# Edge attention of a graph kernel, walked in turns of sixteen chunks instead of sixteen neighbouring tiles

**Profile.** How to read it: one execution, slowest core, us unless ns; L and a number is a source line. 1 busy time by engine, 2 the same in 40 slices (tenths; PEclk the granted TensorE clock), 3 DMA queues, 4 the chain that set the end, 5 groups by cost and what they waited for, 6 DMA issues and landing times. The chain is left out here.

```text
span 9648.4 us, 232525 instructions
## 1 busy us (share of the span) xinstructions
PE 7150.2 (74%) x40035; PEld 5952.9 (62%) x40036; DVE 6435.7 (67%) x24059; ACT 3183.5 (33%) x10758; POOL 5437.2 (56%) x6221
## 2 busy tenths in 40 slices
PE   7789999999778888888865666666656777726774
PEld 5578888888667777777753444444445666626663
DVE  8755555555567777777766555555556777887777
ACT  7533333333144445554421000000000111117874
POOL 4467776666656666666666777777770000005665
PEclk9866666666578888888867777788886777768997
DMA  1043333333242111111123333333334333305553
GB/s 44 15 111 104 105 104 102 104 100 102 67 126 53 51 52 51 50 51 49 48 55 101 112 113 112 113 113 112 113 112 118 104 104 103 104 11 128 145 145 93
DMA packets 1057785, 868.47 MB, mean 90 GB/s; under 512 B 214824, under 2 KB 950424, under 8 KB 1057736
## 3 DMA queue, kind: packets, MB, share of 16 engines
q0 software_dynamic: 179664, 437.87, 14.9%
q1 hardware_dynamic: 643032, 319.49, 12.8%
q10 hardware_dynamic: 235040, 110.58, 4.0%
HBM read 578.04 MB, written 287.84 MB: 90 GB/s over the span
## 5 line engine op out<-in xcount | busy, mean ns | idle before, releaser
L1421 POOL DMA_INDIRECT spmm_rows<-h_table,spmm_index_ring x3136 | 2967.4, 946 | 1472.1 <-issue 885.4
L1492 PE MATMUL bank<-spmm_rows,spmm_hot 128*128 x6660 | 1947.8, 394 | 118.1 <-SPq L1398 77.3
L1766 POOL DMA_INDIRECT kv_sorted<-expand_payload,expand_where_ring x1568 | 1519.0, 969 | 501.0 <-issue 419.7
L1466 DVE TENSOR_TENSOR region_ab<-region_ab,bank 128x128 f32 x3330 | 955.9, 287 | 1210.5 <-PE bank L1492 1165.8
L1787 PE MATMUL bank<-region_ab,expand_hot_t 128*128 x3336 | 1122.7, 495 | 748.7 <-DVE expand_hot_t L1803 747.2
L1492 PEld LDWEIGHTS bank<-spmm_rows,spmm_hot 128*128 128x128 f32 x6660 | 1418.8, 264 | 215.1 <-issue 186.4
L2153 POOL TENSOR_TENSOR mix_mixed<-mix_v_rows,region_ab 128x512 f32<-128x512 f32 x420 | 467.6, 1135 | 1767.1 <-DMA mix_v_rows<-kv_sorted 1470.3
L1819 DVE SCALAR_TENSOR_TENSOR expand_payload<-expand_payload,region_c,bank 128x256 f32 x1668 | 801.7, 481 | 893.8 <-SPq L1731 425.1
L1787 PEld LDWEIGHTS bank<-region_ab,expand_hot_t 128*128 128x128 f32 x3336 | 774.6, 243 | 957.6 <-issue 829.4
L1450 DVE TENSOR_SCALAR spmm_hot<-iota_bf,lo_slots 128x128 f32<-128x128 bf16 x3334 | 1003.8, 301 | 20.1 <-issue 18.9
L1891 PE MATMUL bank<-region_ab,score_hot_t 128*128 x3360 | 691.3, 370 | 159.5 <-issue 79.1
(11 more groups left out here) (341 smaller groups left out, 13560.2 us busy)
## 6 DMA issues: line engine op xcount, KB each, us to landing
score_k_rows<-kv_sorted SPq DMA_DIRECT2D x420, 288.0 KB, 3.0
mix_v_rows<-kv_sorted SPq DMA_DIRECT2D x420, 256.0 KB
spmm_beside_attr_sb<-in_edge_attr_dram ACTq DMA_DIRECT2D x390, 256.0 KB
spmm_rows<-h_table,spmm_index_ring POOLq DMA_INDIRECT x3136
kv_sorted<-expand_payload,expand_where_ring POOLq DMA_INDIRECT x1568
kv_sorted<-spmm_beside_blank SPq DMA_DIRECT2D x1, 15232.0 KB
kv_sorted<-spmm_beside_blank SPq DMA_DIRECT2D x98, 136.0 KB
h_table<-region_ab SPq DMA_DIRECT2D x28, 448.0 KB, 3.0
```

The costliest lines, as they stand in the source:

```text
L1421: nc.gpsimd.indirect_dma_start(rows[:, h * HALF + k, :], None, table, bass.IndirectOffsetOnAxis(ap=index_ring[:, h, k:k + 1], axis=0)).the ...
L1466: nc.vector.tensor_tensor(here, here, sum_bank[k % 2][:, 0:D], ALU.add).then_inc(added, 1)
L1492: nc.tensor.matmul(sum_bank[k % 2][:, 0:D], hot[:, k % HOTS, :], tile_of(rows, place[k % HALF]), start=True, stop=True).then_inc(summed, 1)
L1766: nc.gpsimd.indirect_dma_start(kv_sorted, bass.IndirectOffsetOnAxis(ap=where_ring[:, h, k:k + 1], axis=0), payload[:, h * HALF + k, 0:ROW] ...
```

**Timings so far.**

| | us |
|---|---|
| three runs: median (lowest to highest) | 9643.72 (9641.81 to 9655.95) |
| the profiled execution, its own time | 9650.23 |
| its span, first to last instruction | 9648.4 |
| busy in the span: PE, PEld | 7150.2 (74%), 5952.9 (62%) |
| busy: DVE, ACT, POOL | 6435.7 (67%), 3183.5 (33%), 5437.2 (56%) |
| granted TensorE clock, mean | 0.761 |

**Task.**

```python
q = (x @ q_w.T + q_b).reshape(n, HEADS, HEAD_DIM)          # 8 heads of 16
scores = jnp.einsum('ehd,ehd->eh', q[row], k[col]) / jnp.sqrt(jnp.float32(HEAD_DIM))
scores = scores + edge_emb @ eb_w.T + eb_b
seg_max = jax.ops.segment_max(scores, row, num_segments=n)
exp_scores = jnp.exp(scores - seg_max[row])
seg_sum = jax.ops.segment_sum(exp_scores, row, num_segments=n)
attn = exp_scores / (seg_sum[row] + 1e-10)
out = jax.ops.segment_sum(attn[..., None] * v[col], row, num_segments=n)
x = _layernorm(x + out.reshape(n, HIDDEN) @ out_w.T + out_b, axis=-1)
```

**Modification.** The 16 tiles of a turn are now one of each chunk: turn i has tiles i, 105 + i, 210 + i and so on (`kv_turns`). The scores of a turn are then just the 128 by 128 block that one transpose turns around, and the same holds for the flags and, in the mix, for the weights.

- Score: two turns of `k_rows` buffers instead of one; ACT copies q from PSUM to SBUF (`keep_q`), POOL multiplies it with k, and DVE keeps the one-hots, the sum and the bias. Per turn, PE compares places by three small matmuls (`compare`), turns the scores (`move_scores`) and the flags (`move_breaks`), DVE makes the flags (`flag`), and ACT stores both (`keep_scores`, `keep_breaks`). One copy of the places goes; the other is made in soft.
- Soft: only the scans and the subtraction are left, three quarters of which are DVE's and one quarter POOL's.
- Mix: v is loaded straight into `mixed`, two turns of it, and multiplied in place; per turn, ACT takes the exponentials, PE turns them, ACT copies them beside v. PSUM holds four banks of two tiles instead of eight of one. A third of clearing `sums` goes to POOL.

```diff
+    kv_turns = kv_sorted.rearrange("(p c t) f -> p t c f", p=P, c=CHUNKS)
...
+                def load(i, b, m):
                     for j in range(GROUPS):
-                        need(sp, scored, (i - 1) * GROUPS + j + 1)
-                        need(sp, lows_kept, (i - 1) * GROUPS + j + 1)
-                        sp.dma_start(k_rows[:, j, :, :], kv_tiles[:, bass.ds(i * TURN + j * GROUP, GROUP), 0:PART]).then_inc(k_in[j], 16)
+                        need(sp, scored, (i - 2) * GROUPS + j + 1)
+                        need(sp, lows_kept, (i - 2) * GROUPS + j + 1)
+                        rows = kv_turns[:, bass.ds(i, 1), j * GROUP:(j + 1) * GROUP, 0:PART]
+                        sp.dma_start(k_rows[:, b, j, :, :], rows.rearrange("p a c f -> p (a c) f")).then_inc(k_in[b][j], 16)
...
+                def keep_q(g, b):
+                    act.wait_ge(q_ready, g + 1)
+                    need(act, product, g - 1)
+                    act.copy(q_sb[:, b, :], bank[2 + b][:, :]).then_inc(q_kept, 1)
...
+                        pool.wait_ge(q_kept, n + 1)
+                        need(pool, reduced, n - 1)
+                        g.tensor_tensor(qk[:, j % 2, :].rearrange("p (m d) -> p m d", d=D),
+                                        q_sb[:, j % 2, :].rearrange("p (m d) -> p m d", d=D),
+                                        k_rows[:, b, j, :, 0:D], ALU.mult).then_inc(product, 1)
...
-                        need(pe, product, g - 1)
+                        need(pe, q_kept, g - 1)
...
+                        if j == 1 and not static_turn(i, 0, 1):
+                            compare_turn(i - 1)
+                        if j == 2 and not static_turn(i, 0):
+                            move_scores(i - 1, 1 - b)
+                        if j == 3 and not static_turn(i, 0, 1):
+                            move_breaks(i - 1)
...
-                        v.tensor_tensor(qk[:, :].rearrange("p (m d) -> p m d", d=D), bank[2 + j % 2][:, :].rearrange("p (m d) -> p m d", d=D),
-                                        k_rows[:, j, :, 0:D], ALU.mult).then_inc(product, 1)
...
+                        if not (static_turn(i, S_TURNS - 1) and j == GROUPS - 1):
+                            one_hots(i * GROUPS + j + 1, (j + 1) % 2)
+                        if j > 0:
+                            score(i, b, j - 1)
+                        elif not static_turn(i, 0):
+                            score(i - 1, 1 - b, GROUPS - 1)
+                        if j == 2 and not static_turn(i, 0, 1):
+                            flag(i - 1)
...
+                nc.gpsimd.tensor_tensor(scores_t[:, BY_VECTOR:], scores_t[:, BY_VECTOR:], seg_max[:, BY_VECTOR:], ALU.subtract)
...
+                v.tensor_tensor(scores_t[:, 0:BY_VECTOR], scores_t[:, 0:BY_VECTOR], seg_max[:, 0:BY_VECTOR], ALU.subtract)
...
+                        need(sp, summed, (i - 2) * PAIRS + (j // 2 + 1) * GROUP)
+                        rows = kv_turns[:, bass.ds(i, 1), chunks_of(j), PART:ROW]
+                        sp.dma_start(mixed[:, b, chunks_of(j), 0:D], rows.rearrange("p a c f -> p (a c) f")).then_inc(v_in[b][j], 16)
...
+                    pool.wait_ge(placed, i + 1)
...
+                    act.activation(weights_t[:, b, :], scores_t[:, bass.ds(i * P, P)], ACT.Exp).then_inc(exped, 1)
...
+                    act.copy(mixed[:, b, :, D:W], bank[6 + b][:, 0:P].rearrange("p (c h) -> p c h", h=HEADS)).then_inc(placed, 1)
...
+                    nc.tensor.transpose(bank[6 + b][:, 0:P], weights_t[:, b, :], ident[:, :]).then_inc(turned, 1)
```

More of the change, by code:

```diff
@@ L1883, in turn, with move_breaks @@
+                def move_breaks(count):
+                    pe.wait_ge(flagged, count)
+                    need(pe, kept_b, count - 1)
+                    nc.tensor.matmul(bank[5][:, 0:P], flags[:, :, :].rearrange("p c h -> p (c h)"), break_diag[:, :],
+                                     start=True, stop=True).then_inc(b_moved, 1)
+                def turn(i, b, m):
                     for j in range(GROUPS):
                         g = i * GROUPS + j
-                        if not (last and j == GROUPS - 1):
+                        if not (static_turn(i, S_TURNS - 1) and j == GROUPS - 1):
@@ L2165, in turn @@
                     for j in range(GROUPS):
[L2166 to L2170 removed]
+                        mine = slice(chunks_of(j).start + (0 if j % 2 else SHARE), chunks_of(j).stop)
@@ L2174, in turn @@
-                        act.activation(mine, mine, ACT.Relu, bias=ones[:, 0:1], scale=-1.0).then_inc(near_ready, 1)
-                        act.copy(mixed[:, j, :, D:W], weights[:, tiles_of(i, j), :]).then_inc(joined, 1)
-                turn(0)
-                with act.Fori(1, S_TURNS) as i:
-                    turn(i)
+                        act.activation(hot[:, b, mine, :], hot[:, b, mine, :], ACT.Relu, bias=ones[:, 0:1], scale=-1.0).then_inc(near_ready, 1)
+                for i in range(2):
+                    exps(i, i)
@@ L2181, in _ @@
+                by_turns(act, turn, ahead=2)
             @block.vector
@@ L2189, in _ @@
                                          float(stream), None, ALU.add))
[L2190 to L2195 removed]
+                dve.wait_ge(cleared, 2)
@@ L2212, in _ @@
-                one_hots(0, 0)
-                turn(0)
-                with dve.Fori(1, S_TURNS - 1) as i:
-                    turn(i)
-                turn(S_TURNS - 1, last=True)
+                        if h == 0:
+                            one_hots(i, b, 1)
+                        elif not static_turn(i, S_TURNS - 1):
+                            one_hots(i + 1, 1 - b, 0)
+                        for k in range(h * GROUP, (h + 1) * GROUP):
+                            dve.wait_ge(summed, i * PAIRS + k + 1)
+                            for stream in range(2):
+                                need(dve, added, i * TURN + k * 2 + stream - 1)
+                                here = tile_of(sums, place[k * 2 + stream])
+                                v.tensor_tensor(here, here, bank[k % RING][:, stream * W:(stream + 1) * W], ALU.add).then_inc(added, 1)
@@ L2218, in _ @@
+                one_hots(0, 0, 0)
+                by_turns(dve, turn)
                 _, meet = nc.values_load_multi_w_load_instructions(
```

431 lines of the change are left out of this document (209 added, 222 removed).

**Estimate beforehand.** Score was taken to be bound by a ring of waits, with PE next, and the mix by DVE. Score -147 + 5, soft -82 + 3 and mix -4 made -225 us: 9419 us against the 9643.7 median, range 9330 to 9565.

**Outcome.** Run time went down by 3.4%.

The changed kernel takes 9326.49 us (median of 4 runs, 9321.21 to 9330.97) where the kernel before takes 9649.83 beside it: a ratio of 0.9663, 95% interval 0.9646 to 0.968. That is some 323 us less where 225 were forecast, and 4 us under the low end of the range. The profiled execution took 9325.89 us, its span 9324.3.

The account below looks back on a forecast made before the run.

Parts of the forecast that it names:

- Score, the bound: Score: DVE needs at most 1.95 us a group, PE bounds; 2.49 us a group, -147 us for the stage.
- So PE is late next: Score: with transfers out of the ring, PE bounds a group, 2.28 us at the upper clock, 2.86 at the lower.
- Score, the clock: Score: PE's clock rises from 0.74 to 0.82, 64% of the time at the upper level.
- The rival with the clock up: Score: PE stays at the upper clock, 2.28 us a group, 9331 us in all; chance 19%.
- the prediction's own formula: Score: upper-level share times 2.28 us plus lower-level share times 2.86 us a group; 2.49 us forecast.
- Score, the loads: Score: two turns of k take the transfer out of the ring of waits; SP issues the same 420 loads.
- The pieces from 16 places: Loads in score and mix: costed at nothing; as a rival, some 80 us more, 9499 us; chance 4%.
- The exclusion: Score and mix: POOL and DVE exclude each other, holding up bias adds and one-hots, 9814 us; chance 6%.
- one of the prediction's own signs of being wrong: Score: DVE's bias add taking several hundred ns would show the score forecast wrong.
- Soft: Soft: -82 us of removed stretches, +3 us for the subtraction; about 155 us from last bias add to mix.
- Mix: Mix: DVE's 7.19 us a turn stay, 750 to 760 us; only the start gains, -4 us.
- Sum: Whole kernel: -147 + 5 - 82 + 3 - 4 = -225 us, giving 9419 us.

Follow-up runs that it names:

- the run where DVE has time to spare: Bias add of score moved from DVE to POOL, behind its next product, against the changed kernel with masked waits: 9257.57 us.
- the later reading: DVE's reading of node places in the mix moved behind the one-hots in two halves, against the changed kernel with masked waits: 9281.54 us.

**Why the prediction was wrong, step by step.**

**Score, the bound: wrong.** "DVE needs at most 1.95 us" a group failed. The adds were taken to fall between POOL's products; the add was priced at its 0.19 us of before and takes 0.66, and the waits for POOL come on top. The change took DVE's own need from 2.32 only to 2.15 us, and a group takes the same 2.34 with the product on DVE. "So PE is late next" failed with it: without the adds on DVE a group takes 2.14 us, under the 2.28 that PE alone was to need, and moving PE's pauses changes nothing.

**Score, the clock: wrong.** This is the term that made the forecast too long: I took 0.82, which put 36% of the time at 2.86 us a group; the stage ran at 0.95. (The bound that I had wrong, DVE's, went the other way.) The rival with the clock up was right about the clock, and at 0.95 (90% upper) the prediction's own formula gives 0.9 x 2.28 + 0.1 x 2.86 = 2.34 us, exactly what was measured. That is chance: the runs show 2.34 to be the bound of DVE and POOL, with PE below it. The reason given for the higher clock, that PE's pauses shrink, holds in direction: held up by k loads, PE has 0.54; in the change 0.95; in the run where DVE has time to spare, 1.00. What sets it at 0.95 and not at 0.82 stays open. Busy shares would not have told: PE is busy 493 of 600 us at 0.54 and 447 at 1.00, and a q matmul takes 427 ns on average in the first and 287 in the second. The Trainium skill's page TensorE: Matmul & The Clock Gate, section "What's actually happening", has activity release the clock; these runs agree as far as the held-up PE is the slow-clocked one.

**Score, the loads: right.** Two turns of k take the transfer out of the ring; without them the stage is slower than before. How much of the gain the second buffers and the later product have by themselves was not run. The pieces from 16 places cost nothing that shows, so that rival falls.

**The exclusion: right in mechanism, in the wrong place.** I gave it 6% as a way to be slower, with "an add is due 0.8 us after a product ended" against it. The product takes 1.27 us, not 1.06, and the adds meet it in three groups of four (316 of 420); a bias add of several hundred ns was one of the prediction's own signs of being wrong. The Trainium skill, SBUF — State Buffer, "Who interferes with whom", says that a VectorE instruction with two inputs in SBUF contends with a GpSimd one that reads SBUF, and that a sum never does. The 658 ns of the adds and the unchanged 675 of the sums agree. Held-up adds cost no time against before, but, with the add's own 0.19 us, 0.2 us a group of what could have been won (2.34 against 2.14, some 85 us). In the mix the one-hots' mean rose from 710 ns (the group of L2194 before) to 787, 16 us in 210.

**Soft: right.** 155 us from the last bias add to the mix, and a subtraction of 17.73 us.

**Mix: wrong.** "DVE keeps every add, both one-hots and the register reads, so its 7.19 us a turn stay." The adds stayed, but what set their distance was not their own 0.29 us: it was the rows ahead of each on DVE's sequencer, whose going I put at nothing. With two tiles in a bank one wait for PE serves two adds, nearly all the instructions that only wait go, adds start 229 ns apart (median) instead of 297, and the stage is 36 us shorter. The kernel's text showed that a wait would go; I priced only what engines execute.

**Sum.** The miss is 66 us in score, where the clock was mis-sized (0.82 for 0.95) and the bound misnamed, and 36 in the mix, where DVE's sequencer was left out.

**What to carry to other kernels.**

Ask of an instruction handed to another engine whether both then read the same memory at once: here it freed 0.68 us and took as much back in stops. Where a chain of short operations starts at even distances longer than they take, count the rows of the sequencer between them, waits and register work, not the operations. And a wait that the profile puts down to another engine may be the waiting engine's own reading of registers; moving the reading tells.

**What the hardware showed that was not expected.**

- Rows of the sequencer have a price where short operations follow each other: 1043 more waiting and register instructions on DVE's made the mix 54 us longer, with every add at 293 ns as before. 840 waits that are already met, most of them riding on instructions that stood there, made it only 13 us longer.
- POOL's product of two full inputs of 128 by 512 took 1267 ns; in the mix, by weights repeated over 16 places, 1057. DVE's adds did not slow it: it took 1268 in the run without them.
- PE's clock was 1.00 in score with the bias add on POOL and in the mix with the later reading, and 0.54 where transfers of k held PE up; its busy share was the higher one there, with q matmuls of 427 ns on average against 287.
